# GpSimd's routed program without its loop: scatters that wait on the landing directly, and two memsets moved ahead of the gathers

## The chip, the core and the metric

The kernel runs on one core of a Trainium2 chip. The metric is the device time of one execution in microseconds (us). Most executions of the kernel agree within 0.3%. A profile shows one execution, with the busy time of TensorE (PE), its weight loads (PEld), VectorE (DVE), ScalarE (ACT), GpSimd (POOL) and the queue of SyncE (SPq).

## What is computed

Four sequences of 512 tokens pass a cross-attention, then a transformer block whose feed-forward part is a mixture of 16 experts. Only that last part matters here: each token goes to the 6 experts with the largest gate values, the result is weighed, and it is added to a shared expert and the residual.

```python
logits = t @ gate_w.T
probs = jax.nn.softmax(logits, axis=-1)
topv, topi = jax.lax.top_k(probs, K)              # K = 6 of E = 16
topv = topv / jnp.sum(topv, axis=-1, keepdims=True)
cw = jnp.zeros((T, E), t.dtype).at[jnp.arange(T)[:, None], topi].add(topv)
g = jnp.einsum('td,eid->eti', t, eg_w)
u = jnp.einsum('td,eid->eti', t, eu_w)
hh = jax.nn.silu(g) * u
routed = jnp.einsum('eti,edi,te->td', hh, ed_w, cw)
shared = jax.nn.silu(t @ sg_w.T) * (t @ su_w.T) @ sd_w.T
out = x + (routed + shared).reshape(b, s, d)
```

## The kernel before

The program runs in stages one after another: cross-attention, self-attention, a second normalisation, the shared expert with the routing tables, and the routed experts. The change lies in the last stage, `routed_experts`, which starts some 1412 us into the span.

The routed work is cut into 111 units. A unit is 128 slots of one expert: the rows of 128 tokens are gathered, multiplied by that expert's gate and up matrices (gate_up), passed through silu and a product, transposed, multiplied by the down matrix (down), weighed, and added to the output rows of those tokens. Units of one expert follow one another, 6 or 7 per expert. Every matrix product is done as three products of high and low parts (`matmul3`, lines 66 to 68).

Each engine has its own program over the units, written out for the first and last units and as a loop in the middle; semaphores order the engines against each other, and each engine works strictly in the order of its program.

- SyncE loads the experts' weights into `ring`, which has three slots. An expert is 16 transfers of 272 KB each (line 1695). The loads of the first two wait only for the stores `stored` at the stage's start; each later load starts when TensorE is done with the expert that held its slot.
- TensorE, for unit n: the three transposes of `prod` (line 1785), gate_up of unit n+1, then down of unit n, which waits for `hT_lo` of the unit and for the weighed rows of the unit before the last. For units 0 and 1 the step begins with four transposes (line 1752) of rows that were gathered into `xg`. Ahead of unit 0's step stands `pe.wait_ge(pool_0, 2)`: the third part of `prod` must have been set to zero.
- ScalarE does silu, turns and copies the gathered rows (`xm`, line 1831) and makes the high parts.
- VectorE, in a unit's step: the product (line 1904), a transpose of gathered rows (1891), the gather indices `gidx` (1916), then `weigh` of the unit before (index copy `sidx`, line 1897, and `y`, line 1899), `hT_lo` (1908) and `xT_lo` (1882). `weigh` of unit n fills one of two buffers, so it waits until n-1 scatters have landed, that is until scatter n-2 has. Whatever stands behind it on VectorE waits too.
- GpSimd gathers rows into `xp` (line 1702) six units ahead, and adds `y` of each unit to the output with an accumulating indirect DMA, the scatter (line 1706). A scatter may start only when the one before it has landed (`added`), since the same token's row can stand in both. Scatter n below is that of unit n, counted from 0.

In GpSimd's program a `take_waits` stands ahead of each gather and each scatter, 202 in all: an addition of one column into `carry` (line 1713) that takes the waits that were written ahead of it, after which the DMA follows in the engine's order. Six steps form the body of the loop at line 1740, which runs 16 rounds; the last steps, from scatter 97 on, are written out, and the last nine scatters have no gather and no `carry` ahead of them. The two memsets of `carry` and of the third part of `prod` stand behind the first eight gathers.

Of the kernel before, what the change touches and what calls it, by code (L numbers as in the profile page):

```python
# [21 lines left out]
P = 128  # L22
# [14 lines left out]
I = 352  # L37
# [6 lines left out]
UNITS = (T * TOPK + E * (P - 1)) // P  # L44
# [1592 lines left out]
def routed_experts(nc, sem, counters, ps, ident, token_of, weight_of, expert_of, base_of, ends_of, rows, ring, xg, ld_first, ld_x, ld_ring,  # L1637
# [6 lines left out]
    NI = len(IT)  # L1644
# [8 lines left out]
    HELD, QUAD = 3, 32  # L1653
    ROUND = 2 * HELD
    MOVES = (P // QUAD) ** 2
    POOL_ROUNDS = (UNITS - 4 - ROUND) // ROUND
    DVE_ROUNDS = (UNITS - 2 - 2 - ROUND) // ROUND
    ACT_ROUNDS = (UNITS - 2 - 4) // ROUND
    FIRST = 16 * begin.shape[-1]
    STORED = 16 * (NB - 1 + ST)  # L1660
    with ExitStack() as ctx:
# [5 lines left out]
        prod = sb("prod5", [P, NI * P])  # L1667
# [7 lines left out]
        carry = sb("carry5", [P, 1])  # L1675
        ps_g, ps_u, ps_x, ps_h, ps_d = ps[0], ps[1], ps[2:4], ps[4], ps[5:7]

        pool_0 = sem("pool_05")
# [3 lines left out]
        @block.sync  # L1682
        def _(sp):
            for i in range(ST):
                sp.dma_start(last_out[:, i, :], last_rows[:, i * D:(i + 1) * D]).then_inc(stored, 16)
            sp.wait_ge(stored, STORED)
            for e in range(1, E):
                if e >= SLOTS:
                    done = sp.value_load(ends_of[0:1, e - SLOTS:e - SLOTS + 1], min_val=0, max_val=UNITS)
                    sp.wait_ge(pe_d, ONE + done)  # L1690
                sp.wait_ge(ld_ring, LOADED + PER_EXPERT * (e - 1))
                for half in range(2):
                    for k in range(PIECES):
                        at, source = (e % SLOTS * 2 + half) * EW + k * PIECE, (NSH + e) * EW + k * PIECE
                        sp.dma_start(ring[:, at:at + PIECE].bitcast(F32), split_w[half][:, source:source + PIECE]).then_inc(ld_ring, 16)
            sp.wait_ge(ld_ring, LOADED + PER_EXPERT * (E - 1))

        @block.gpsimd
        def _(pool):
            def gather(k, index):  # L1700
                b = k // 2 % HELD
                nc.gpsimd.indirect_dma_start(xp[b][:, k % 2, :], None, rows, bass.IndirectOffsetOnAxis(ap=index, axis=0),  # L1702
                                             bounds_check=T + P - 1, oob_is_err=True).then_inc(ld_p[b], 16)

            def scatter(q):
                nc.gpsimd.indirect_dma_start(out, bass.IndirectOffsetOnAxis(ap=sidx[q][:], axis=0), y[q][:], None,  # L1706
                                             bounds_check=T + P - 1, oob_is_err=True,
                                             compute_op=ALU.add).then_inc(added, 16)

            def take_waits(done):  # L1710

                pool.wait_ge(pool_c, ONE + done)  # L1712
                nc.gpsimd.tensor_tensor(carry[:], ident[:, 0:1], ident[:, 0:1], ALU.add).then_inc(pool_c, 1)  # L1713

            def step(m, pair, k, gathers=True):

                if gathers:
                    pool.wait_ge(dve_i, ONE + m - 3)
                    pool.wait_ge(act_m, ONE + MOVES * (pair - 4))  # L1719
                    take_waits(2 * m - 8)  # L1720
                    gather(k, gidx[k % ROUND][:])
                pool.wait_ge(dve_y, ONE + m - 2)
                pool.wait_ge(added, FIRST + 16 * (m - 3))
                if gathers:
                    take_waits(2 * m - 7)
                scatter(1 - k % 2)

            for q in range(2):
                nc.gpsimd.indirect_dma_start(xg[q][:, 1, :], None, rows, bass.IndirectOffsetOnAxis(ap=token_of[:, q + 2:q + 3], axis=0),
                                             bounds_check=T + P - 1, oob_is_err=True).then_inc(ld_x[q], 16)  # L1730
            for k in range(4, 4 + ROUND):
                gather(k, token_of[:, k:k + 1])
            nc.gpsimd.memset(carry[:], 0.0).then_inc(pool_0, 1)
            nc.gpsimd.memset(prod[:, I:NI * P], 0.0).then_inc(pool_0, 1)
            pool.wait_ge(pool_0, 2)
            pool.wait_ge(added, FIRST)
            pool.wait_ge(stored, STORED)
            pool.wait_ge(dve_y, ONE + 1)
            scatter(0)
            with pool.Fori(0, POOL_ROUNDS) as g:  # L1740
                for j in range(ROUND):
                    step(ROUND * g + (4 + j), HELD * g + (4 + ROUND + j) // 2, 4 + ROUND + j)
            for m in range(4 + ROUND * POOL_ROUNDS, UNITS + 3):
                step(m, (m + ROUND) // 2, m + ROUND, gathers=m + ROUND < UNITS)
            pool.wait_ge(added, FIRST + 16 * UNITS)

# [192 lines left out]
def program(nc, x, ctxT, wqkT, bqk, ln1, ln2, wqk, wv, wo, gateT, whole, out):  # L1939
    with ExitStack() as ctx:  # L1940
# [26 lines left out]
        with ExitStack() as stream:  # L1967
# [11 lines left out]
            with ExitStack() as early:  # L1979
# [17 lines left out]
            shared_expert(nc, sem, of_routed, ps, ident, HS, hT, logits, token_of, weight_of, expert_of, base_of, ends_of,  # L1997
                          slab, warm, ring, split_w, tiled(out), stored, xg, rows, ld_first, ld_ring, added, begin, spill)
        routed_experts(nc, sem, of_routed, ps, ident, token_of, weight_of, expert_of, base_of, ends_of, rows, ring, xg, ld_first, ld_xg, ld_ring,
                       added, begin, stored, split_w, out, tiled(out)[NB - 1], last_rows)  # L2000

# [47 lines left out]
```

## Time and profile before

| what | value |
|---|---|
| median of 3 runs | 2161.27 us (2157.8 to 2164.25) |
| the profiled execution | 2163.06 us, of which its span (first to last instruction) 2161.3 us |
| PE, DVE, ACT, POOL busy in the span | 2079.7, 1200.2, 1083.6, 969.6 us |
| mean granted TensorE clock | 0.99 of full speed |
| PE busy from 1450 to 2130 us (routed units) | 659.20 of 680 us |
| PE busy from 1300 to 1450 us (where the routed stage starts) | 137.37 of 150 us |

Times of instructions below are counted from the span's start. A view by line gives the number of instructions, their busy time, and the idle time of the engine ahead of them with what ended it; the chain of waits follows the end of the span backwards from each piece of work to what released it. The granted clock is a share of TensorE's 2.4 GHz: 1.0 is that level, 0.5 is 1.2 GHz. A DMA instruction on GpSimd shows as busy for 1 to 2 us; its transfer lands later, and the chain of waits shows the time from the instruction's start to the landing as one "DMA" piece.

### The profile page before, as it was taken

The page shows a single profiled execution, that of the slowest core. Times are in us where ns is not written, and L with a number is a line of the kernel's source. Part 1 is how long each engine was busy: PE and PEld are TensorE (multiplying, and loading weights), DVE is VectorE, ACT ScalarE, POOL GpSimd, SP SyncE. Part 2 cuts the span into 40 slices and gives each one's busy share as a digit, 9 for nine tenths or more (in the row PEclk, how much of TensorE's full clock was granted, in tenths as well). Part 3 has the DMA queues.
Part 4 walks back from the last instruction along what each step waited for, and adds up shares of the span by engine and source line. Part 5 has one row for each costly group of instructions (what it writes and reads, how often), then busy time and mean ns, then how long its engine had stood idle before and what let it go on. Part 6 is the DMA issues. An engine that isn't in the chain of part 4 may idle for free. (4 is left out here: it accounts for less than half of the span.)

```text
span 2161.3 us, 39406 instructions
## 1 busy us (share of the span) xinstructions
PE 2079.7 (96%) x11422; PEld 1803.0 (83%) x11423; DVE 1200.2 (56%) x2621; ACT 1083.6 (50%) x2760; POOL 969.6 (45%) x992
## 2 busy tenths in 40 slices
PE   7899999999999999999998999989999999999996
PEld 6788888988888898888986777779888988898996
DVE  6756566464655646466467577635444445444553
ACT  6634344343443434344345213247767777777773
POOL 2545454544544455354531414335444445444542
PEclk9999999999999999999999999999999999999998
DMA  3214343443434334343433411086776777677543
GB/s 111 94 69 163 125 141 117 159 160 107 158 118 153 124 134 166 119 138 123 143 131 146 156 68 49 23 292 164 204 198 162 181 206 185 164 188 201 106 78 39
DMA packets 140694, 300.66 MB, mean 139 GB/s; under 512 B 16800, under 2 KB 16800, under 8 KB 138592
## 3 DMA queue, kind: packets, MB, share of 16 engines
q1 hardware_dynamic: 115392, 241.26, 31.8%
q0 software_dynamic: 24960, 58.21, 14.3%
q8 instruction: 27, 0.44, 0.1%
q10 hardware_dynamic: 288, 0.53, 0.1%
q14 instruction: 27, 0.22, 0.0%
HBM read 177.51 MB, written 122.42 MB: 139 GB/s over the span
## 5 line engine op out<-in xcount | busy, mean ns | idle before, releaser
L1831 ACT COPY xm<-xp 32x256 f32<-32x256 f32 x864 | 348.4, 403 | 21.0
L774 POOL TENSOR_TENSOR chunk_hi<-chunk_raw,zero 128x512 fp32r<-128x512 f32 x153 | 159.4, 1042 | 244.3 <-DMA chunk_raw<-in_whole 244.3
L1706 POOL DMA_INDIRECT out<-y,sidx x111 | 178.3, 1606 | 112.6 <-DVE y L1899 48.1
L1005 DVE TENSOR_TENSOR pT_lo<-ps,pT_hi 128x384 fp32r<-128x384 f32 (+2 forms) x256 | 111.2, 455 | 177.0 <-ACT pT_hi L937 172.7
L1713 POOL TENSOR_TENSOR carry<-ident 128x1 f32<-128x1 f32 x202 | 90.9, 450 | 259.1 <-DMA out<-y,sidx 243.3
L776 POOL TENSOR_TENSOR chunk_raw<-chunk_raw,chunk_hi 128x512 fp32r<-128x512 f32 x153 | 197.6, 1292 | 12.0
L923 ACT ACTIVATE prob<-ps,negmax 128x512 f32<-128x512 f32 (+3 forms) x256 | 131.7, 527 | 110.1 <-DVE negmax L967 110.1
L978 DVE SCALAR_TENSOR_TENSOR HS<-ps,rinv,HS 128x512 f32<-128x512 f32 x260 | 176.7, 739 | 2.6 <-PE ps L68 2.6
L1904 DVE TENSOR_TENSOR prod<-ps,silu 128x352 f32<-128x352 f32 x111 | 58.1, 524 | 212.6 <-PE ps L68 209.4
L66 PE MATMUL ps<-ring,xT_0hi 128*128 x448 | 150.1, 335 | 1.2 <-DVE xT_0lo L1882 1.2
L66 PE MATMUL ps<-ring,xT_1hi 128*128 x440 | 147.9, 336 | 0.0
L74 ACT ACTIVATE corner<-ps 128x128 f32<-128x128 f32 x128 | 35.6, 278 | 223.9 <-PE ps L68 223.9
L66 PE MATMUL ps<-wv_or_qk_hi,hT_hi 128*128 128x256 f32 x512 | 145.6, 284 | 0.7 <-PEq L133 0.7
L68 PE MATMUL ps<-wv_or_qk_hi,hT_lo 128*128 128x256 f32 x512 | 144.9, 283 | 0.0
L67 PE MATMUL ps<-wv_or_qk_lo,hT_hi 128*128 128x256 f32 x512 | 144.9, 283 | 0.0
L67 PE MATMUL ps<-ring,xT_0hi 128*128 x448 | 144.3, 322 | 0.0
L68 PE MATMUL ps<-ring,xT_0lo 128*128 x448 | 144.2, 322 | 0.0
L67 PE MATMUL ps<-ring,xT_1hi 128*128 x440 | 142.3, 323 | 0.0
L68 PE MATMUL ps<-ring,xT_1lo 128*128 x440 | 142.1, 323 | 0.0
L66 PE MATMUL ps<-ring,hT_hi 128*128 x333 | 130.9, 393 | 7.1 <-DVE hT_lo L1908 7.1
L937 ACT CAST pT_hi<-ps 128x384 fp32r<-128x384 f32 (+2 forms) x256 | 98.2, 418 | 78.4 <-PE ps L877 78.4
L68 PE MATMUL ps<-ring,hT_lo 128*128 x333 | 131.2, 394 | 0.0
(342 smaller groups left out, 6139.0 us busy)
## 6 DMA issues: line engine op xcount, KB each, us to landing
ring<-split_weights SPq DMA_DIRECT2D x240, 272.0 KB
chunk_raw<-in_whole SPq DMA_DIRECT2D x153, 256.0 KB, 2.7
split_weights<-chunk_hi SPq DMA_DIRECT2D x153, 256.0 KB, 2.4
split_weights<-chunk_raw SPq DMA_DIRECT2D x153, 256.0 KB, 2.6
xg<-in_wqk SPq DMA_DIRECT2D x16, 512.0 KB, 3.7
x_spill<-x SPq DMA_DIRECT2D x4, 1024.0 KB, 4.0
xg<-in_wv SPq DMA_DIRECT2D x8, 512.0 KB, 3.4
xg<-in_wo SPq DMA_DIRECT2D x8, 512.0 KB, 5.0
```

What stands on the lines that cost most here:

```text
L66: nc.tensor.matmul(out, lhs[0], rhs[0], start=start, stop=False)
L67: nc.tensor.matmul(out, lhs[0], rhs[1], start=False, stop=False)
L68: return nc.tensor.matmul(out, lhs[1], rhs[0], start=False, stop=stop)
L774: nc.gpsimd.tensor_tensor(chunk_hi[k][:], chunk_raw[k][:], zero[:].to_broadcast([P, CH]), ALU.add).then_inc(chunk_high, 1)
L776: nc.gpsimd.tensor_tensor(chunk_raw[k][:].bitcast(F32R), chunk_raw[k][:], chunk_hi[k][:].bitcast(F32), ALU.subtract).then_inc(chunk_low, 1)
L923: nc.scalar.activation(prob[i][:], ps_s[i][:, 0:(i + 1) * P], ACT.Exp, bias=negmax[:, s % 2, i:i + 1], accum_out=rsum[:, s % 2, i:i + 1]). ...
L937: nc.scalar.copy(pT[0][:, 0:split, i * P:(i + 1) * P], ps_t[k % 2][:, 0:split * P].rearrange("p (j t) -> p j t", t=P)).then_inc(act_t, 1)
L978: nc.vector.scalar_tensor_tensor(out=hs, in0=ps_w[i][:], scalar=rinv[:, (s - 1) % 2, i:i + 1], in1=hs, op0=ALU.mult, op1=ALU.add).then_inc ...
L1005: nc.vector.tensor_tensor(pT[1][:, 0:split, w], ps_t[k % 2][:, 0:split * P].rearrange("p (j t) -> p j t", t=P), pT[0][:, 0:split, w].bitca ...
L1706: nc.gpsimd.indirect_dma_start(out, bass.IndirectOffsetOnAxis(ap=sidx[q][:], axis=0), y[q][:], None, bounds_check=T + P - 1, oob_is_err=Tr ...
L1713: nc.gpsimd.tensor_tensor(carry[:], ident[:, 0:1], ident[:, 0:1], ALU.add).then_inc(pool_c, 1)
L1831: nc.scalar.copy(xm[b][rows_to, :, g, :], block_of).then_inc(act_m, 1)
```

## The change

Three things change, all in GpSimd's program of `routed_experts`:

1. The loop of 16 rounds is gone. All 110 steps from m = 4 on are written out, so the values that semaphores are compared with are constants rather than registers.
2. In a step, the wait for the last scatter's landing (`added`) now stands behind the second `take_waits`, directly ahead of the scatter. The `carry` operation is still there, and now waits only for `y`.
3. The two memsets stand ahead of the eight gathers.

```diff
-    POOL_ROUNDS = (UNITS - 4 - ROUND) // ROUND
...
                 pool.wait_ge(dve_y, ONE + m - 2)
-                pool.wait_ge(added, FIRST + 16 * (m - 3))
                 if gathers:
                     take_waits(2 * m - 7)
+                pool.wait_ge(added, FIRST + 16 * (m - 3))
                 scatter(1 - k % 2)
 
+            nc.gpsimd.memset(carry[:], 0.0).then_inc(pool_0, 1)
+            nc.gpsimd.memset(prod[:, I:NI * P], 0.0).then_inc(pool_0, 1)
             for q in range(2):
...
                 gather(k, token_of[:, k:k + 1])
-            nc.gpsimd.memset(carry[:], 0.0).then_inc(pool_0, 1)
-            nc.gpsimd.memset(prod[:, I:NI * P], 0.0).then_inc(pool_0, 1)
...
-            with pool.Fori(0, POOL_ROUNDS) as g:
-                for j in range(ROUND):
-                    step(ROUND * g + (4 + j), HELD * g + (4 + ROUND + j) // 2, 4 + ROUND + j)
-            for m in range(4 + ROUND * POOL_ROUNDS, UNITS + 3):
+            for m in range(4, UNITS + 3):
                 step(m, (m + ROUND) // 2, m + ROUND, gathers=m + ROUND < UNITS)
```

GpSimd's instructions at the stage's start, before (`xg` and `xp` are gathered rows, `y0` the weighed rows of unit 0, `normed_rows` the table that is gathered from):

```order
L1729 DMA xg0<-normed_rows,token_of 128x512
L1729 DMA xg1<-normed_rows,token_of 128x512
L1702 DMA xp2<-normed_rows,token_of 128x512 x2
L1702 DMA xp0<-normed_rows,token_of 128x512 x2
L1702 DMA xp1<-normed_rows,token_of 128x512 x2
L1733 MEMSET carry5 128x1
L1734 MEMSET prod5 128x32
L1706 DMA out<-y0,sidx0 2176x512 [waits stored,dve_y,added,pool_05]
```

And the same place now:

```order
L1727 MEMSET carry5 128x1
L1728 MEMSET prod5 128x32
L1730 DMA xg0<-normed_rows,token_of 128x512
L1730 DMA xg1<-normed_rows,token_of 128x512
L1701 DMA xp2<-normed_rows,token_of 128x512 x2
L1701 DMA xp0<-normed_rows,token_of 128x512 x2
L1701 DMA xp1<-normed_rows,token_of 128x512 x2
L1705 DMA out<-y0,sidx0 2176x512 [waits stored,dve_y,added,pool_05]
```

The memset of `prod`, for which TensorE waits, is no longer behind eight DMAs.

GpSimd's instructions of one step inside the loop before, from a gather's `carry` on (ISA and REGISTER_ALU rows are waits on a register's value and the arithmetic on that register):

```order
L1712 ISA [waits act_m5,dve_i]
L1713 TENSOR_TENSOR carry5<-ident 128x1 [waits pool_c5]
L1702 DMA xp2<-normed_rows,gidx5 128x512
L1723 ISA [waits dve_y]
L1712 REGISTER_ALU [waits added]
L1713 TENSOR_TENSOR carry5<-ident 128x1 [waits pool_c5]
L1706 DMA out<-y0,sidx0 2176x512
```

And two such steps now, the first for scatter 1 and the second for scatter 2:

```order
L1712 TENSOR_TENSOR carry5<-ident 128x1 [waits pool_c5,act_m5,dve_i]
L1701 DMA xp2<-normed_rows,gidx4 128x512
L1712 TENSOR_TENSOR carry5<-ident 128x1 [waits pool_c5,dve_y]
L1705 DMA out<-y1,sidx1 2176x512 [waits added]
L1712 TENSOR_TENSOR carry5<-ident 128x1 [waits pool_c5,act_m5,dve_i]
L1701 DMA xp2<-normed_rows,gidx5 128x512
L1712 TENSOR_TENSOR carry5<-ident 128x1 [waits pool_c5,dve_y]
L1705 DMA out<-y0,sidx0 2176x512 [waits added]
```

The wait for `added` has moved from ahead of the second `carry` onto the scatter itself; no instruction of another engine has moved.

## Rows read from the trace of the kernel before

**Rows 1.** The page, part 1: busy us, share of the span, instructions.

```profile
PE 2079.7 (96%) x11422; PEld 1803.0 (83%) x11423; DVE 1200.2 (56%) x2621; ACT 1083.6 (50%) x2760; POOL 969.6 (45%) x992
```

**Rows 2.** Who waited for whom, 1436 to 2142 us: total us, times, longest.

```profile
POOL carry L1713 <- DMA out<-y,sidx: 243.3, 95, 5.4
...
DVE sidx L1897 <- DMA out<-y,sidx: 113.6, 59, 5.8
```

**Rows 3.** The chain of waits, 1503 to 1538 us: start, us, what.

```profile
1509.33 0.02 issue
...
1509.49 0.18 POOL carry L1713
...
1510.25 4.74 DMA out<-y,sidx
...
1515.91 7.99 DMA out<-y,sidx
...
1524.82 7.43 DMA out<-y,sidx
...
1533.18 0.56 DVE hT_lo L1908
```

**Rows 4.** The chain of waits: unit 1, the last late unit, two late ones.

```profile
1435.38 0.33 PE ps L1785 x3
...
2004.28 0.54 PE ps L1785 x3
...
2129.06 0.33 PE ps L1785 x3
...
2135.29 0.33 PE ps L1785 x3
```

**Rows 5.** PE in order of time at the stage's start; idle time and releaser in brackets.

```profile
1423.86 0.66 PE L1752 MATMUL ps<-ident,xg 128*128 128x128 f32 x4 [3.39 <-POOL prod L1734]
...
1425.84 0.90 PE L1785 MATMUL ps<-ident,prod 128*128 128x128 f32 x3 [1.32 <-issue]
...
1435.22 0.49 PE L1785 MATMUL ps<-ident,prod 128*128 128x128 f32 x3
```

**Rows 6.** DVE in order of time: the product of unit 0.

```profile
1420.58 0.52 DVE L1904 TENSOR_TENSOR prod<-ps,silu 128x352 f32<-128x352 f32 x1 [5.20 <-PE ps L68]
```

**Rows 7.** POOL in order of time: the first gather, scatters 0 and 3.

```profile
1413.40 1.01 POOL L1729 DMA_INDIRECT xg<-normed_rows,token_of  x1 [5.68 <-POOLq L1183]
...
1436.74 1.63 POOL L1706 DMA_INDIRECT out<-y,sidx  x1 [12.93 <-DVE y L1899]
...
1459.61 1.58 POOL L1706 DMA_INDIRECT out<-y,sidx  x1 [0.57 <-DVE gidx L1916]
```

**Rows 8.** DMA issues, 1412 to 1430 us: out<-in, times, median us to landing.

```profile
xg<-normed_rows,token_of POOLq DMA_INDIRECT x2, 5.0
```

**Rows 9.** Stretches: us, busy us of five engines, PEclk, DMA share, GB/s.

```profile
1424.80:1431.70 6.90, 5.86 (x21) 5.87 (x22) 1.25 (x2) 4.41 (x11) 0.00 (x0) 0.51 1.03 390
...
1444.40:1452.60 8.20, 8.20 (x49) 7.64 (x48) 3.66 (x9) 7.21 (x17) 2.85 (x3) 1.00 1.06 365
...
1504.50:1509.30 4.80, 4.80 (x30) 4.54 (x29) 2.56 (x6) 3.90 (x11) 2.88 (x3) 1.00 0.53 70
```

**Rows 10.** The chain of waits at the span's end: start, us, what.

```profile
2143.09 4.91 DMA out<-y,sidx
2148.11 0.72 issue
2148.84 1.54 POOL out L1706
```

**Rows 11.** DVE and POOL in order of time: a late `y`, a scatter beside `y`.

```profile
1532.51 0.75 DVE L1899 TENSOR_SCALAR y<-ps,weight_of 128x512 f32<-128x512 f32 x1
...
1813.08 1.58 POOL L1706 DMA_INDIRECT out<-y,sidx  x1 [0.58 <-DVE gidx L1916]
...
1813.82 0.75 DVE L1899 TENSOR_SCALAR y<-ps,weight_of 128x512 f32<-128x512 f32 x1 [0.86 <-PE ps L68]
```

## The prediction

> **What bounds the kernel now.** Start with the page's first part: PE is busy for 2079.7 us, 96% of the span [rows 1]. So a gain can come only from PE's idle time and from work that it does at a low clock; a change on GpSimd counts where PE in the end waits for GpSimd.
>
> The second view is who waited for whom in the routed stage [rows 2]. The `carry` ahead of a scatter or gather waited for a scatter's landing 95 times, 243.3 us in all. Only the carries ahead of scatters carry that wait, and there are 101 of them: nearly every scatter is held by the landing of the one before, not by its data. VectorE waited for a landing 59 times, at `sidx`.
>
> The third view is the chain of waits [rows 3]. It reads as a ladder: landing at 1509.33, `carry` at 1509.49, scatter at 1510.25, landing 4.74 us later, and so on. From landing to start is 1510.25 - 1509.33 = 0.92 us, so a rung takes 4.74 + 0.92 = 5.66 us, less than a unit of PE (2135.29 - 2129.06 = 6.23 us) [rows 3, 4]. But while SyncE loads an expert's weights, a scatter takes 7.99 us and its rung 1524.82 - 1515.91 = 8.91 [rows 3]; the share of the DMA engines in use is then about full, 1.06 beside 0.53 in a fast rung [rows 9]. Each expert's load (16 transfers of 272 KB) slows about two scatters, so 6 or 7 rungs take some 40.5 or 46 us where PE needs 37.4 or 43.6. The ladder falls behind, VectorE stands at `sidx`, `hT_lo` behind it comes late, and PE's down product waits: after the landing at 1524.82 + 7.43 = 1532.25 `hT_lo` starts only at 1533.18 [rows 3].
>
> How much PE loses this way is in the fourth view: unit 1's transposes at 1435.38 and the last late unit's at 2004.28 (unit 88), the last of all at 2135.29 (unit 109) [rows 4]. 108 units in 699.91 us; at 6.23 they take 672.8. So 27 us of PE are lost to the ladder. PE's last stall is at unit 88, held by scatter 84, since `weigh` of unit 86 waits for that landing. From then on PE runs through. The end of the kernel is therefore scatter 84's landing plus a constant, and scatters 1 to 84 are one serial chain.
>
> At the stage's start there is a second loss. PE stood idle for 3.39 us until the memset of `prod`, then 1.32 us after four transposes, and began unit 0's transposes only at 1425.84 [rows 5], although `prod` was ready at 1420.58 + 0.52 = 1421.10 [rows 6]. That memset stood behind eight gathers, of which the first started at 1413.40 [rows 7]. Then PE ran at half clock (0.51) through the 6.9 us from 1424.8 to 1431.7, right after that idle time [rows 9].
>
> **The change part by part.** *The memsets.* They now run before the first gather's start at 1413.40 [rows 7]; at worst they push the gathers back by a quarter of a microsecond. PE is free at 1423.86 - 3.39 = 1420.47 [rows 5] and needs the gathered `xg`, which lands 5.0 us after its issue [rows 7, 8], at 1418.4: in time. The four transposes take 0.66 us at most; the 1.32 us behind them are address loads of PE's sequencer, which then has no wait to stand at and can do them while the gate_up of unit 0 still runs. So unit 0's transposes start between 1421.1 (when `prod` is ready) and 1422.5 (with the 1.32 us left), 3.4 to 4.7 us earlier. With the idle time gone I expect the low clock of 1424.8 to 1431.7 gone too: 6.9 us at half speed hold 3.5 us of work, another 3.4 us. So unit 1 starts up to 4.7 + 3.4 = 8 us sooner, at least 3.4; I take 7.5, at 1427.7 instead of 1435.22 [rows 5].
>
> That is not yet a gain, since the ladder decides the end. Scatter 0 starts 1.52 us after unit 1's transposes (1436.74 - 1435.22), so at about 1429.2 [rows 5, 7]. But the loads of experts 1 and 2 run through this time whatever PE does (1.06 of the DMA engines at 1444 to 1452 [rows 9]), so scatters 0, 1 and 2 would each take a slow rung of about 9 us: scatter 3 at 1429.2 + 27 = 1456.2, against 1459.61 before [rows 7]. That is 3.4 us gained; with no slow-down all 7.5 would remain, and scatter 0's second half may fall between the two loads. I take 4.5, bounds 2 and 7.5.
>
> *The direct wait.* What does a scatter cost from the landing when nothing stands between? One scatter shows it, the last: it has no `carry`, and its data were ready. The landing is at 2143.09 + 4.91 = 2148.00, the start at 2148.84: 0.84 us, of which 0.72 pass after the release, inside GpSimd [rows 10]. So `carry` (0.18 us [rows 3]) lay almost wholly under the scatter's own start-up, and its removal from the path is worth 0.92 - 0.84 = 0.08 us. Over 83 rungs (scatter 1 to 84): 6.6 us. Bounds: nothing gained (0.92 again) at one end, and the whole of `carry`, 0.18, at the other: 0 to 15 us. I take the row of the same situation, 0.84. The moved `carry` itself costs nothing: it waits for `y` alone, which comes about 1 us after the landing before last, and runs behind the gather in the 4.7 us of flight. Nothing is queued behind the waiting scatter but the next gather, which stood behind it before as well.
>
> A rule can be put beside this. The Trainium skill, Perfetto Trace Analysis, section "DMA Instruction — SWDGE (GPSIMD)", has such an instruction decoded and put into a wait queue before its semaphores are looked at, so only a hand-over would follow the release. The row of the last scatter, 0.72 us after its release, does not look like that; by the rule the time would come out as in the second rival below.
>
> *The loop.* In the loop the waits go through registers; the branch lies inside the 0.92 us or beside a flight. I count nothing for it, and 0.1 us for each of 16 rounds at most, 1.6 us. The code that is now written out comes after long waits of GpSimd (243.3 us of them [rows 2]), which hide what its fetching may take.
>
> *Sum.* 4.5 + 6.6 = 11.1 us, from PE's 27 us of stalls plus the start. The profiled execution took 2163.06 us, 1.8 more than its span of 2161.3, and 1.8 more than the median 2161.27; the sum gives 2152 for that execution and 2150 for the median. I forecast **2150 us**.
>
> **The rivals.** *First, the direct wait brings nothing.* If the start-up of 0.92 us is GpSimd's own and the last scatter was quicker only because no VectorE work ran beside it, the start alone remains: 2161.3 - 4.5 = 2157, or 2155 with the loop's 1.6. For it: a single row carries the 0.84. Against it: a scatter with `y` running beside it took 1.58 us, as the others did [rows 11], so VectorE does not seem to be what costs the 0.08.
>
> *Second, a waiting scatter is already prepared.* Then only the 0.12 us to the release remain of the 0.92, a rung falls to about 4.9 us (8.1 in a load), 7 rungs with two slow ones take 40.7 us, under PE's 43.6, and the ladder never holds PE: all 27 us of stalls go and most of the 7.5 at the start, so 2161.3 - 33 = 2128. Against it stands the last scatter's 0.72 us.
>
> *Third, a released scatter is held by VectorE, and the kernel gets slower.* After a landing VectorE does `sidx` and then `y`, which ran from 1532.51 to 1533.26, until 1.01 us after the landing at 1532.25 [rows 3, 11]. A scatter that comes up at 0.84 us is now in the middle of `y`; if it has to wait until `y` has ended, it starts at 1.02, or at 1.06 with a hand-over, 0.10 to 0.14 us later than before, on 83 rungs 8 to 12 us, less the 4.5 of the start: 2165 to 2168. The point from which this decides is a landing-to-start of 0.92 + 4.5 / 83 = 0.97 us. Against it: the scatter at 1813.08 had `y` begin 0.74 us into it and still took its 1.58 us [rows 11]. The Trainium skill, SBUF — State Buffer, section "Who interferes with whom", names the mechanism: some VectorE operations, among them the kind that makes `y`, can lock a port that GpSimd shares, and whichever is issued second waits. The 1.58 us beside `y` show no such lock.
>
> *Fourth, the change doesn't do what it says:* the wait ends up on `carry` again. The order of instructions speaks against it; it would be the first rival's time.
>
> **How the numbers follow.** Forecast (2145 to 2155): 0.60. First and fourth rival (2154 to 2159): 0.20. Second (2126 to 2138): 0.08. Third (2163 to 2170): 0.08. The remaining 0.04 is spread. The bounds of the unknown costs move the forecast by 2.5 to 3 us for the start and up to 8 for the direct wait; a range of 2139 to 2159 takes in the forecast with these bounds and the first rival, and leaves out the second and third. About 0.3% (6.5 us, below 2154.8) is what a measurement can tell from no change. Faster by more: the forecast nearly whole, the second rival and a part of the first: 0.73. Within: 0.20. Slower by more: 0.07.
>
> **What would show it.** In the new profile unit 0's transposes should start near 1421, and the clock should stay at 1.0 to the end of the stage. A scatter in the ladder should start 0.84 us after the landing; 0.92 means the first rival, under 0.3 the second, over 0.97 the third. Scatter 84 should land about 11 us earlier than before, and PE's stalls between unit 1 and unit 109 should still sum to over 20 us. The prediction is wrong if the ladder no longer bounds the end, or if the slow rungs become more because the loads now meet more scatters.

## The result: 2139 us, and the profile after

| comparison | before, us | after, us | ratio, 95% interval |
|---|---|---|---|
| the first | 2160.18 (4 runs) | 2139.08 (4 runs) | 0.990 (0.988 to 0.992) |
| a second, with the experiments | 2153.82 (17) | 2143.39 (6) | 0.9944 (0.9925 to 0.9962) |
| a third, with the experiments | 2154.45 (17) | 2141.01 (6) | 0.994 (0.9923 to 0.9958) |

The change makes the kernel faster, by 0.6 to 1%. The first comparison gives 21 us, where 11 were forecast (2150 / 2161.27 = 0.9948); the second and third give 12 to 13. So there are two questions: whether the terms of the sum were right, and where the first comparison's other 8 us came from.

The profiled execution after has a span of 2137.5 us. Its part 1, beside [rows 1]:

```profile
PE 2075.3 (97%) x11422; PEld 1801.5 (84%) x11423; DVE 1200.6 (56%) x2621; ACT 1082.9 (51%) x2760; POOL 972.2 (45%) x992
```

*The stage's start* in the trace after: PE, then GpSimd, in order of time (start, us, engine, line, operation, names; in brackets the idle time ahead and its releaser), then a stretch as in [rows 9].

```profile
1411.09 1.06 PE L1748 MATMUL ps<-ident,xg 128*128 128x128 f32 x8 [1.10 <-PEq L1183]
...
1418.76 0.60 PE L1748 MATMUL ps<-ident,xg 128*128 128x128 f32 x4
1419.61 0.55 PE L1781 MATMUL ps<-ident,prod 128*128 128x128 f32 x3 [0.25 <-DVE prod L1900]
```

```profile
1411.09 0.12 POOL L1728 MEMSET prod<- 128x32 f32 x1
1411.82 1.02 POOL L1730 DMA_INDIRECT xg<-normed_rows,token_of  x1 [0.61 <-issue]
...
1427.86 1.63 POOL L1705 DMA_INDIRECT out<-y,sidx  x1 [5.81 <-DVE y L1895]
...
1452.02 1.58 POOL L1705 DMA_INDIRECT out<-y,sidx  x1 [5.48 <-DMA out<-y,sidx]
```

```profile
1424.80:1431.70 6.90, 6.90 (x43) 6.43 (x42) 2.44 (x6) 4.92 (x12) 1.63 (x1) 1.00 1.04 390
```

The stage itself began at 1412.74 before (PE's first eight transposes of `xg`) and at 1411.09 here; that 1.65 us lies ahead of anything that was changed, and in the other profiles the stage begins anywhere between 1408.4 and 1415.2. Counted from there, unit 0's transposes come 13.10 - 8.52 = 4.58 us sooner, unit 1's (1435.22 before, 1426.34 now) 7.23, and scatter 3 (1459.61, now 1452.02) 46.87 - 40.93 = 5.94 [rows 5, 7]. The idle time of 3.39 and 1.32 us is gone, the clock is 1.00 where it was 0.51, and the gathers are not late: the first starts 0.73 us into the stage, before 0.66. Not every execution gains as much. Every profile of the kernel before and of the changed one also has a stretch at half clock ahead of unit 0, and in the second of the three profiles of the changed kernel it lasted 6.8 us (1414.6 to 1421.4) where the others have 3.4; there unit 0 came 3.2 us sooner and unit 1 5.9.

*Who waited for whom*, 1428 to 2118 us, beside [rows 2]:

```profile
POOL out L1705 <- ACT xm L1827: 141.5, 46, 5.9
POOL out L1705 <- DMA out<-y,sidx: 136.6, 50, 5.5
DVE sidx L1893 <- DMA out<-y,sidx: 68.9, 48, 5.8
```

The wait has moved from `carry` to the scatter, as it should. The first of these lines is a trap: no scatter waits for `xm`. The chain of waits below shows why it is there. The chain is from the second profile of the changed kernel, whose ladder it follows for some units:

```profile
1456.07 4.62 DMA out<-y,sidx
...
1460.75 0.56 issue
1461.31 0.04 POOLq L1711
...
1461.41 0.03 POOLq L1701
...
1461.52 4.76 DMA out<-y,sidx
...
1467.10 7.52 DMA out<-y,sidx
...
1475.45 8.07 DMA out<-y,sidx
...
1484.45 0.56 DVE hT_lo L1904
```

From landing to start is 1461.52 - (1456.07 + 4.62) = 0.83 us, against 0.92 [rows 3]; the median over the ladder is 0.82. In these 0.83 us GpSimd's queue already passes the waits of the next `carry` (line 1711) and the next gather (1701), whose `xm` had long come; the view names that later releaser. Two slow scatters of 7.52 and 8.07 us end in a late `hT_lo`, as before: the ladder is still there. In the first profile after, what PE loses that way is seen in the busy time of the routed units (us, then PE's; before it was 629.20; in the later profiles it is 634.33 before, 641.72 and 637.31 after):

```profile
1450.00:2100.00 650.00, 643.89 (x3687) 593.61 (x3686) 322.86 (x715) 489.81 (x1125) 321.08 (x397) 1.00 0.69 173
```

Scatter 84 starts at 1966.25, against 1990.90. The 24.65 us between the two profiles come apart like this, from the starts and landings of scatters 1 to 84 in both traces:

| piece | before | after | less |
|---|---|---|---|
| start of the stage | 1412.74 | 1411.09 | 1.65 |
| from there to scatter 1 | 31.69 | 25.30 | 6.39 |
| landing to start, 83 rungs | 79.90 | 70.33 | 9.57 |
| start to landing, 83 rungs | 466.58 | 459.53 | 7.05 |

The second and third pieces are the change's own. The fourth was not in the forecast, and the experiments turn on it. It lies beside the loads: the 13 loads from expert 3 on lengthened the scatters beside them by 67.0 us before and by 60.0 after, counted as in "What sets the landing times" below.

### The profile page after: what moved, and what is told of

The parts are those of the page before. It is cut to its first block and busy times, and to the rows that moved or that the text cites. A ratio compares the mean times of both kernels' runs of the same rounds, so it can differ in the third digit from the quotient of the medians.

```text
span 2137.5 us, 39149 instructions
## 1 busy us (share of the span) xinstructions
PE 2075.3 (97%) x11422; PEld 1801.5 (84%) x11423; DVE 1200.6 (56%) x2621; ACT 1082.9 (51%) x2760; POOL 972.2 (45%) x992
## 5 line engine op out<-in xcount | busy, mean ns | idle before, releaser
L66 PE MATMUL ps<-ring,hT_hi 128*128 x333 | 131.0, 393 | 4.1 <-DVE hT_lo L1904 4.1
L67 PE MATMUL ps<-ring,hT_hi 128*128 x333 | 131.3, 394 | 0.0
```

The lines of the kernel that those rows point to most:

```text
L66: nc.tensor.matmul(out, lhs[0], rhs[0], start=start, stop=False)
L67: nc.tensor.matmul(out, lhs[0], rhs[1], start=False, stop=False)
```

## The experiments

Names: "the changed kernel" is that of the diff above. All runs are timed beside the kernel before on the same chip, whose median was 2153.8 to 2154.5 us in three sets and 2158.9 in the last.

### The parts one by one

*The memsets alone.* The kernel before, with the two memsets ahead of the gathers:

```diff
+            nc.gpsimd.memset(carry[:], 0.0).then_inc(pool_0, 1)
+            nc.gpsimd.memset(prod[:, I:NI * P], 0.0).then_inc(pool_0, 1)
             for q in range(2):
```

> The kernel before with the two memsets moved ahead of the first gathers and nothing else. After the whole change the first scatter stood 8.9 us earlier in the span and the first unit's transposes lost their 5 us wait. Theory A (the chain of scatters sets the end, and each part of the change adds its own): unit 1's transposes come about 7 us sooner after unit 0's start of the stage, the chain keeps 5 to 6 us of it, landing to start stays 0.92, time 6 us below the kernel before (4.5 to 7.5). Theory B (the start also sets how the scatters' landings fall against the ring's loads, and the 8 us less of landing time came from that): 6 plus 8, 14 us below. Theory C (the later rungs swallow the start): within 2 us of before.

Measured: 2149.34 us, ratio 0.9981 (0.9971 to 0.9991), 4.1 us less; landing to start 79.90 us over 83 rungs, exactly that of before. Theory A's mechanism holds, just under its range of 4.5 to 7.5. But this kernel, which keeps the old wait, has the *lowest* sum of landing times of the first six profiles: 442.7 us in rungs 3 to 84, that is for scatters 3 to 83, where the first profile of before has 453.6 and that of the changed kernel 445.6. So such a fall needs no direct wait.

*The loop alone*, written out, with the wait left where it was:

```diff
-            with pool.Fori(0, POOL_ROUNDS) as g:
-                for j in range(ROUND):
-                    step(ROUND * g + (4 + j), HELD * g + (4 + ROUND + j) // 2, 4 + ROUND + j)
-            for m in range(4 + ROUND * POOL_ROUNDS, UNITS + 3):
+            for m in range(4, UNITS + 3):
                 step(m, (m + ROUND) // 2, m + ROUND, gathers=m + ROUND < UNITS)
```

> The kernel before with GpSimd's loop written out and nothing else; the small operation stays between landing and scatter. Theory A: the 0.08 us more at every sixth scatter goes (13 of them in rungs 3 to 84), 1 us below before (0 to 2.5), landing to start 0.92 throughout. Theory B (the loop, not the small operation, made the 0.92): landing to start 0.82 and 9 us or more below. Theory C (the written-out program costs fetches of instructions): 0 to 3 us above before.

Measured: 2150.36 us, ratio 0.9982 (0.9969 to 0.9995), 3.9 us less (1.1 to 6.7). Landing to start fell from 79.90 to 78.21 us, 0.89 in most rungs instead of 0.92, and the 1.00 of each sixth is gone. Six of 1.20 to 1.23 are new, at every sixteenth scatter from 3 to 83; they take back 1.9 us, and stand in all three profiles that have the program written out and the old wait, and at these places in no other. Their cause is open. The net 1.7 us is what the trace shows; the rest of the 3.9 lies inside the interval.

*Loop and direct wait, without the memsets* (the changed kernel, with the memsets back behind the gathers):

> The whole change without the moved memsets. Theory A (fewer microseconds from landing to start shorten the rungs, and a chain that lags less meets the ring's loads at other points, so that landing times fall too): landing to start 0.82, 9 us from that and about 6 to 8 from the landing times, 15 us below before (12 to 18), unit 0's transposes still held 5 us. Theory B (the landing times fell because of the earlier start): 9 us below (8 to 11). Sum of landing times of rungs 3 to 84: 453.6 before; A 446 to 448, B 453.

Measured: 2144.6 us, ratio 0.9959 (0.9944 to 0.9974), 8.8 us less. Landing to start 70.32 us, 7.9 less than with the loop alone: 6.0 of that is 0.07 us in every rung, and 1.9 is the six long rungs, which are gone. Its start in PE's order is that of [rows 5] again:

```profile
1420.69 0.66 PE L1749 MATMUL ps<-ident,xg 128*128 128x128 f32 x4 [3.31 <-POOL prod L1734]
1422.67 0.90 PE L1782 MATMUL ps<-ident,prod 128*128 128x128 f32 x3 [1.32 <-issue]
```

The landing times of rungs 3 to 84 sum to 446.7, which looked like theory A; the time, 9 us, is theory B's. Neither is right about the landing times, as the next runs show.

*Memsets and loop, without the direct wait* (the changed kernel with the wait put back ahead of `carry`):

> The whole change without the direct wait: memsets moved, loop written out, the small operation still between landing and scatter. Theory A: 6 us of the start and 1 of the loop, 7 us below before (5.5 to 9), 14 above the whole change; sum of landing times of rungs 3 to 84 near 453. Theory B (the landing times follow the start): 15 us below before, sum near 446.

Measured: 2147.67 us, ratio 0.9967 (0.9954 to 0.998), 7.1 us less: theory A's time, though landing times are 447.6. Its landing to start is 78.17 us.

### Both kernels again

> The changed kernel once more, with more runs. Theory A (the landing times that fell by 8 us between the two profiles differ from run to run and have nothing to do with the edits; then the parts add up): 4.7 us of the memsets alone and 9.4 of loop and direct wait together, 14 below the kernel before (10 to 17), ratio 0.9935. Theory B (the landing times fall only with all edits together): 20 us or more below, ratio 0.990. Sum of landing times of rungs 3 to 84 by both about 445, landing to start 0.82.

> The kernel before once more, for a second profile on the chip that also ran the parts. Ratio 1.000. Theory A (landing times belong to the run): sum of landing times of rungs 3 to 84 between 442 and 449 as in the profiles of the four parts, end of rung 84 near 1985. Theory B (they belong to the kernel): 453 again, as in the first profile of before.

> The changed kernel a third time, beside the two variants of its loads. By the parts and the second comparison (0.9944): 12 us below the kernel before, ratio 0.9925 to 0.996. If the first comparison's 0.990 was the kernel's and the second chip's an exception: 0.990.

Measured: the changed kernel 0.9944 and 0.994, the kernel before 1.0001 (0.9989 to 1.0014). Theory A: 12 to 13 us, about the sum of the parts. The second profile of the kernel *before* has 460.57 us of landing times over the 83 rungs where the first had 466.58, and the three of the changed kernel have 459.53, 459.09 and 464.74. The two kernels overlap: the fourth piece of the table above is not the edit's. The loads' cost says the same: 59.5 to 67.0 us in the five profiles with the old wait (the two of before and the memsets, the loop, and both together), 60.0 to 68.2 in the four with the direct wait. Landing to start, by contrast, is 79.90 and 79.90 before, and 70.33 in all three after.

### What sets the landing times

In each of these nine profiles some 25 of the scatters 3 to 84 are slow, two or three beside each of the 13 loads from expert 3 on; the packets of the ring's queue give the time from a scatter's start to the load's first packet. In thirteen profiles, these nine and those of the four variants with tied loads below, there are 169 loads. Here they are by that distance (means; cost: landing times of the three scatters from there on, less 3 x 4.8 us):

```
first packet after the scatter's start   loads   landing times, us   cost, us
under 1.45 us                               47   7.6  7.7  4.7          5.6
1.45 to 3.2 us                              85   5.9  7.8  4.9          4.3
3.2 to 3.6 us                                3   5.1  8.1  6.2          5.0
over 3.6 us                                 34   4.8  8.2  6.7          5.3
```

That the distance sets the cost was the suspicion after the first six profiles. To test it the load was tied to the ladder: SyncE, which now waits only until PE is done with the slot, also waits for the landing of a scatter, and passes the time to the next scatter's start with one-element transfers.

```diff
                     sp.wait_ge(pe_d, ONE + done)
+                    sp.wait_ge(added, FIRST + 16 * done - 16)
                 sp.wait_ge(ld_ring, LOADED + PER_EXPERT * (e - 1))
+                if e >= SLOTS:
+                    for k in range(4):
+                        sp.dma_start(passed[0:1, k:k + 1], ident[0:1, 0:1]).then_inc(passing, 16)
```

*With four:*

> The changed kernel with each expert's load held until a scatter has landed, and some 1.5 us more by four one-element transfers ahead of it, so that its first packet follows the next scatter's start by about 2 us. In six profiles a load cost the scatters beside it 4.0 to 4.4 us where its first packet came 1.5 to 3.2 us after a scatter's start, and 5 to 6.8 us where it came sooner or later. Theory A (that distance sets the cost): the loads cost 4.2 us each instead of 5.0, 9 us less of landing time, of which the end keeps 5 (2 to 8) below the changed kernel. Theory B (the distance only goes along with it, a load costs what it costs): within 1.5 us of the changed kernel. Theory C (the loads, about 6 us later, come too late for their experts): slower.

Measured: 2139.45 us, ratio 0.9936 (0.9921 to 0.9952), no clear difference from the changed kernel's 0.9944. The aim was missed, and usefully: 12 of the 13 first packets came 3.6 to 4.0 us after a scatter's start. The load was issued 1.7 to 2.1 us after that start, and its first packet left 1.6 to 2.3 us after the issue, where 0.96 us is usual. The cost was 64.7 us for the 13 loads, 5.0 each, nearer to the table's last line than to its cheap one.

*With three, and with none:*

> As the variant with four one-element transfers, with three. With four, the ring's first packet came 3.65 to 3.9 us after a scatter's start (the one-element packets at 0.4), and the three scatters beside a load took 4.8, 8.1 and 6.5 us, a cost of 5.0 us as in the changed kernel. One transfer less is 0.6 us of issue less, and the issue then falls before the stretch in which packets waited: first packet at 2.0 us. Theory A (the distance sets the cost): landing times 5.9, 7.9 and 4.8, 4.2 us a load, the stage 5 us shorter than the changed kernel's (2 to 8). Theory B: 5.0 us a load, no shorter.

> As above with no one-element transfer: the ring's first packet falls at 0.1 to 0.3 us after a scatter's start. Theory A (the distance sets the cost): the first two scatters beside a load take 7 to 8 us each, 5.5 us a load, the stage 2 to 6 us longer than the changed kernel's. Theory B: 5.0 us a load, within 1.5 us of it.

Measured: with three, 2133.72 us, ratio 0.9909 (0.9893 to 0.9924), 7.3 us below the changed kernel beside it; with none, 2150.5 us, ratio 0.998 (0.9968 to 0.9992), 9.5 us above it, more than the 2 to 6 expected. First packets came at 2.1 us in 11 of 13 loads, and at 0.15 us in 12 of 13; the loads cost 56.9 and 72.1 us. Here is one load, that beside scatter 51, in order of time on GpSimd: with three transfers,

```profile
1754.03 1.58 POOL L1711 DMA_INDIRECT out<-y,sidx  x1 [2.28 <-ACT xm L1833]
...
1760.61 1.59 POOL L1711 DMA_INDIRECT out<-y,sidx  x1 [3.02 <-ACT xm L1833]
...
1769.38 1.59 POOL L1711 DMA_INDIRECT out<-y,sidx  x1 [5.50 <-ACT xm L1833]
...
1774.98 1.58 POOL L1711 DMA_INDIRECT out<-y,sidx  x1 [2.33 <-DMA out<-y,sidx]
```

with none,

```profile
1761.24 1.59 POOL L1706 DMA_INDIRECT out<-y,sidx  x1 [2.25 <-ACT xm L1828]
...
1769.76 1.59 POOL L1706 DMA_INDIRECT out<-y,sidx  x1 [5.26 <-DMA out<-y,sidx]
...
1778.25 1.58 POOL L1706 DMA_INDIRECT out<-y,sidx  x1 [5.24 <-ACT xm L1828]
...
1783.67 1.58 POOL L1706 DMA_INDIRECT out<-y,sidx  x1 [2.16 <-DMA out<-y,sidx]
```

and with four.

```profile
1752.98 1.59 POOL L1711 DMA_INDIRECT out<-y,sidx  x1 [2.28 <-ACT xm L1833]
...
1758.34 1.59 POOL L1711 DMA_INDIRECT out<-y,sidx  x1 [1.78 <-ACT xm L1833]
...
1767.09 1.59 POOL L1711 DMA_INDIRECT out<-y,sidx  x1 [5.05 <-DMA out<-y,sidx]
...
1775.44 1.59 POOL L1711 DMA_INDIRECT out<-y,sidx  x1 [5.00 <-ACT xm L1833]
```

Three rungs take 1774.98 - 1754.03 = 20.95 us, 22.43 and 22.46: first one moderate and one slow, then two slow and a fast one, then a fast, a slow and a slow one. When the load's transfers were issued stands in SyncE's queue, with three and with none:

```profile
1753.22 1.85 SPq L1695 DMA_DIRECT2D passed<-ident  x3
1755.11 8.29 SPq L1699 DMA_DIRECT2D ring<-split_weights  x16
```

```profile
1760.42 8.95 SPq L1695 DMA_DIRECT2D ring<-split_weights  x16
```

That is 1.08 us after the scatter's start in the one and 0.82 ahead of it in the other. PE's busy time in the routed units follows, with three (above) and with none (below):

```profile
1450.00:2100.00 650.00, 645.18 (x3719) 597.82 (x3718) 325.37 (x719) 492.35 (x1131) 325.54 (x398) 1.00 0.67 174
```

```profile
1450.00:2100.00 650.00, 633.83 (x3633) 583.50 (x3632) 318.37 (x704) 483.00 (x1109) 316.29 (x396) 1.00 0.68 172
```

Theory A is shown: the same bytes by the same transfers, at another point of the ladder, are worth 16.8 us between best and worst. The one-element transfers are not what does it: the times go with the loads' cost (56.9, 64.7 and 72.1 us with three, four and none) and not with the number of these transfers.

*The direct wait with the loads held.* The variant with three, with the wait back ahead of `carry`:

```diff
+                pool.wait_ge(added, FIRST + 16 * (m - 3))
                 if gathers:
                     take_waits(2 * m - 7)
-                pool.wait_ge(added, FIRST + 16 * (m - 3))
```

> The variant with three one-element transfers (loads at a fixed distance of 2.1 us from a scatter's start), with the wait for the landing put back ahead of the small operation: the direct wait by itself, with the loads' distance held. Theory A (the chain of scatters takes each rung's difference whole): landing to start 0.89 instead of 0.82, 84 rungs, 7.5 to 8 us more from scatter 1 to 84, with landing times as before (438 to 444 in rungs 3 to 84); the time 6 to 8 us above that variant's 2133.7, about 2140.5, ratio 0.9935 to 0.995. Theory B (with the loads held, the chain is too short to set the end, and the small operation costs nothing): within 2 us of 2133.7.

Measured: 2145.08 us beside 2158.88, ratio 0.9939 (0.9921 to 0.9956); against 0.9909 that is 0.0030, or 6.5 us. The two were timed on different chips and their intervals just touch, so the time alone would not decide. The traces do, for theory A: landing to start 78.15 instead of 70.33, the loads' cost 57.2 instead of 56.9. With the loads held, the edit's own piece moves and the loads' does not.

### Is the ladder still the bound?

The changed kernel, with odd units added into a table of their own, so that its output lacks their rows:

```diff
-                nc.gpsimd.indirect_dma_start(out, bass.IndirectOffsetOnAxis(ap=sidx[q][:], axis=0), y[q][:], None,
+                nc.gpsimd.indirect_dma_start((out, odd_rows)[q], bass.IndirectOffsetOnAxis(ap=sidx[q][:], axis=0), y[q][:], None,
...
-                                             compute_op=ALU.add).then_inc(added, 16)
+                                             compute_op=ALU.add).then_inc((added, added_odd)[q], 16)
...
-                pool.wait_ge(added, FIRST + 16 * (m - 3))
+                if k % 2:
+                    pool.wait_ge(added, FIRST + 8 * (m - 3))
+                else:
+                    pool.wait_ge(added_odd, 16 + 8 * (m - 4))
```

> The changed kernel, but odd units add into a table of their own, so a scatter waits for the scatter two units back; the odd units' rows are left out of the output. Theory A (the chain of scatters is still what holds TensorE in the changed kernel): the 12.6 us that units 2 to 110 lost go, 10 us below the changed kernel (7 to 13), so near 24 below the kernel before. Theory B (after the change the chain no longer sets the end; what TensorE lost, it lost to gathers or VectorE): within 3 us of the changed kernel.

Measured: 2122.93 us, ratio 0.9859 (0.9841 to 0.9877), 18 to 20 us below the changed kernel, more than theory A asked for. PE has no idle time in the routed units:

```profile
1450.00:2100.00 650.00, 650.00 (x3760) 605.06 (x3759) 325.33 (x721) 492.08 (x1130) 327.44 (x396) 1.00 0.67 173
```

From the stage's start to the last unit's transposes it took 693.3 us, against 706.5, 708.6 and 713.0 in the changed kernel's three profiles: 13 to 20 us, which is what PE lost to the ladder there (12.6, 13.4 and 19.2 us between units 1 and 110). The 12.6 that the expectation used was the luckiest of the three. So the ladder is still the bound after the change.

## Why the prediction was wrong in size

It had the direction and the mechanism; about half of the first comparison's gain was missing.

- **The step that failed** is one that the sum does not name: it takes 4.74 and 7.99 us [rows 3] as the scatters' own, and so carries one profile's landing times over to the other kernel. That is a term put at nothing without a reason. The landing times depend on where each load meets the ladder, so on everything that shifts either. In the first pair of profiles they were 7.05 us less (466.58 and 459.53), in the kernel's favour by chance: three profiles of the changed kernel have 459.09 to 464.74, and a second one of the kernel before has 460.57. The prediction did say that it would be wrong if the loads came to meet more scatters; it did not see that they could as well meet them better.
- **The account of the first pair.** To the 11.1 us of the sum come 1.9 more at the start (6.39 up to scatter 1, where 4.5 was taken), 3.0 more from landing to start (9.57, where 6.6 was taken), 7.05 of landing times and 1.65 of an earlier stage: 24.7 us at scatter 84. The medians differ by 21, and in the second and third comparison, in whose profiles landing times were 1.5 us under and 4.2 above those of the second profile of before, by 12 to 13.
- **What bounds the kernel.** Right: the ladder of landings. The scatter that sets the end moved, though. In the first profile before, PE's last stall is ahead of unit 88, held by scatter 84, and that scatter's landing stands 142.5 us ahead of the last transposes in both profiles before (2141.36 - 1998.83; the prediction's 2135.29 is unit 109's, and unit 110's, the last of all, follow at 2141.36). In the three profiles after it is 143.4 to 144.5: PE's last stall of more than 0.5 us is now ahead of unit 81, 2.3 us in each. In the first of them the chain of waits shows it held by scatter 77, ahead of unit 81's transposes at 1936.37:

```profile
1923.51 7.66 DMA out<-y,sidx
...
1932.17 0.56 DVE hT_lo L1904
```

So of the 24.65 us at scatter 84 the end kept 23.8 (2141.36 and 2117.60 for the last transposes).

- **The memsets.** Steps right in the first and third profiles after: unit 0 4.58 us sooner in the first (3.4 to 4.7 forecast), unit 1 7.23 (7.5). The second has 3.2 and 5.9, with the longer stretch at half clock. The ladder's share, taken as 4.5, is 5.9 at scatter 3 in the first profile after, 5.9 with the memsets alone, 4.0 and 7.2 in the later profiles of the changed kernel, counted from the stage's start (46.9 to 47.1 before); in the time of that part alone it is 4.1. Sized well, with a spread that the first loads make.
- **The direct wait.** Right in size: 0.07 us in each rung where 0.08 was forecast, 6.0 us over 83 rungs where the sum has 6.6. The 0.84 of the last scatter's row is that scatter's own (it is 0.84 in every profile before and after); in the ladder the released scatter starts after 0.82. The other 1.9 us of the 7.9 are the six long rungs. In time, by differences of ratios, the direct wait is 5.0 us (with the loop, against the loop alone), 5.0 and 5.8 (the changed kernel in the second and third comparison, against memsets and loop) and 6.5 (with the loads held).
- **The loop.** Counted at nothing, 1.6 at most; it is 1.7 in landing to start, and 3.0 and 3.9 in two pairs of times whose intervals contain 1.6.
- **"PE's stalls should still sum to over 20 us"** failed with the landing times: 12.6, 13.4 and 19.2.
- **The base.** The median of 3 runs, 2161.27, stood 7 us above the 64 runs of the kernel before on three chips (2153.8 to 2154.5). On a fourth, where the kernel before had 2158.9, the one profile (loads held, old wait) has 4.84 us for a scatter away from loads, as the first pair does (4.83 and 4.85), and the profiles on the three chips have 4.73 to 4.79 (medians of the scatters under 5.5 us). That part may belong to the chip; no run here shows it. Why all four first runs of the changed kernel were at 2137.7 to 2140.3 is not settled: the profile shows loads that met the ladder well (60.0 us for 13), but only one of the four was profiled.

*The rivals.* The first (nothing from the direct wait) and the fourth fall by 0.82 us and by the pair with the loads held. The second, an already prepared scatter, falls by 0.56 us of GpSimd's own between the release and the next wait in its queue. The rule of the Trainium skill, Perfetto Trace Analysis, section "DMA Instruction — SWDGE (GPSIMD)", that the semaphores are looked at behind the decoding, would, as the prediction reads it, have left only a hand-over there; the trace shows 0.8 us. The third, VectorE's `y` in the way, falls by the 46 scatters of the first profile after that had `y` running at their start: 1.58 to 1.60 us each.

## What to carry to other kernels

Where one serial chain sets the end, cost an edit by the chain's own pieces, but check in a second profile of the *same* kernel which of these pieces stay put: here landing to start was the same to 0.02 us, while landing times moved by 6. A gain of twice the sum is as much a reason to measure again as a gain of nothing. And a big background load can be cheap or dear for a chain of small transfers by its point of arrival alone: tying its start to the chain (one wait and three tiny transfers) gave 7 us more, about as much as the direct wait itself.

## What the runs showed of the hardware

The price of a load by its arrival was not expected: 0.15 us after a scatter's start slows two scatters to 7.6 us, 2.1 us slows the first to 5.9 only and the second to 7.8, and 3.7 us leaves the first alone but slows the second to 8.2 and the third to 6.7. Why is open. The Trainium skill, DMA: Bandwidth & Descriptors, section "Queues, rings and completion order", says that each DMA engine takes turns between its queues by packets; that agrees with 7.6 us beside a load instead of 4.8, and no run here shows whether the turns explain the 2 us.

A load whose issue on SyncE fell 1.7 us after a scatter's start sent its first packet 2.0 to 2.3 us later (with four one-element transfers); one issued at 1.1 us, 1.0 us later (with three).

Scatters 37 and 73 started 1.74 and 1.72 us after the landing instead of 0.82, and before 1.85 and 1.82, in the loop and without it; so the loop's branch is not the cause, which is open. In the first profile after, both ran beside the VectorE work of the next paragraph; that lengthens a scatter, and does not explain its late start.

A scatter does wait for some VectorE work. In the changed kernel's trace, first GpSimd, then VectorE:

```profile
2032.55 1.58 POOL L1705 DMA_INDIRECT out<-y,sidx  x1 [0.68 <-ACT xm L1827]
...
2038.54 1.77 POOL L1705 DMA_INDIRECT out<-y,sidx  x1 [0.43 <-ACT xm L1827]
...
2044.67 1.86 POOL L1705 DMA_INDIRECT out<-y,sidx  x1 [0.35 <-POOL carry L1712]
```

```profile
2031.94 0.68 DVE L1878 TENSOR_TENSOR xT_0lo<-x_turned,xT_0hi 128x512 fp32r<-128x512 f32 x1
...
2038.16 0.68 DVE L1878 TENSOR_TENSOR xT_1lo<-x_turned,xT_1hi 128x512 fp32r<-128x512 f32 x1
...
2044.39 0.68 DVE L1878 TENSOR_TENSOR xT_0lo<-x_turned,xT_0hi 128x512 fp32r<-128x512 f32 x1
```

With 0.07, 0.30 and 0.40 us of `xT_lo` still to run, the scatter takes 1.58, 1.77 and 1.86: it is longer by what is left, less 0.1. The Trainium skill, SBUF — State Buffer, section "Who interferes with whom", has a VectorE operation with two inputs in SBUF contend with a GpSimd instruction that reads SBUF; `xT_lo` is one, `y`, with one input in PSUM, is not, and these rows agree. They do not agree with the same section's account of a probe in which `tensor_tensor` did not stall a DMA: here the scatter's instruction took 0.28 us longer beside one, in the last of these rows. This is the third rival's mechanism with another operation, and but for scatters 37 and 73 it lies behind scatter 84, where it costs nothing.
